# Scaling the attention by its inverse row sums on ScalarE instead of VectorE, with new order tables

### What is the reference?

```python
def _L1_gnn_ref(X, A, Wv, bv, aw, ab, Wk, bk):
    d = Wv.shape[1]
    Xw = X @ Wv + bv
    sj = Xw @ aw[:d, 0]
    si = Xw @ aw[d:, 0]
    e = jax.nn.leaky_relu(sj[:, None, :] + si[:, :, None] + ab[0], negative_slope=0.2)
    alpha_matrix = A * jnp.exp(e)
    transition = alpha_matrix / (jnp.sum(alpha_matrix, axis=-1, keepdims=True) + 1e-12)
    H = jnp.zeros(X.shape[:-1] + (d,), dtype=X.dtype)
    Xk = X
    for k in range(Wk.shape[0]):
        H = H + Xk @ Wk[k] + bk[k]
        Xk = jnp.einsum('bij,bjd->bid', transition, Xk)
    return jax.nn.relu(H)

# the whole: x is (128, 128, 256), adj (128, 128, 128)
h = jnp.maximum(_layernorm(x, axis=-1), 0.0)
x = x + _L0_gnn_ref(h, adj, L0_gnn_W)            # mean aggregation and a linear map
h = jnp.maximum(_layernorm(x, axis=-1), 0.0)
x = x + _L1_gnn_ref(h, adj, ...)                 # attention, two hops
h = jnp.maximum(_layernorm(x, axis=-1), 0.0)
x = x + _L2_gnn_ref(h, adj, ...)                 # hypergraph convolutions, hidden width 512
h = jnp.maximum(_layernorm(x, axis=-1), 0.0)
x = x + _L3_gnn_ref(h, adj, nodemask, ...)       # gate by a softmax over the nodes
```

### Which lines change?

The piece `transition` moves from VectorE's program to ScalarE's: an activation with the function Copy and the inverse row sums as scale, in place of a multiplication by a per-partition scalar. The tables of all five engines are new, with other orders and other distances (`back`), and the loop runs one step more. Two waits come with the new orders: `adjm` waits for the last reader of its slot, and `hidden` for the inverse degree.

```diff
--- before.py
+++ after.py
@@ -12,7 +12,7 @@
 P = 128
 SLOTS = 4
 EPS = 1e-5
-DEPTH = 9
+DEPTH = 10
 
 
 class Graph:
@@ -327,9 +327,9 @@
 
             def step(t, k):
 
-                for piece, back in ((load_gates, 0), (load_mask, 0), (load_scores, 0), (load_w1, 0),
-                    (load_bias, 0), (load_w2, 0), (load_hops, 0), (load_qk, 0), (load_v, 0),
-                    (load_rows, 1), (store, 9), (load, 0)):
+                for piece, back in ((load_gates, 0), (load_bias, 0), (load_scores, 0), (load_w2, 0),
+                    (load_w1, 0), (load_hops, 0), (load_qk, 0), (load_v, 0), (load_mask, 0), (store, 10),
+                    (load, 0), (load_rows, 2)):
                     if (g := in_flight(t, k, back, G)):
                         piece(g)
 
@@ -425,10 +425,10 @@
                     .then_inc(base_done, 1)
 
             def step(t, k):
-                for piece, back in ((base_x, 4), (rstd4, 5), (hidden_scale, 5), (degree_scale, 1),
-                    (shift0, 1), (rstd3, 6), (shift3, 6), (x1_bias, 3), (x1_sum, 2), (base_h2, 4),
-                    (base_beta, 4), (rstd1, 2), (shift1, 2), (rstd0, 0), (x2_sum, 3), (base_sum, 5),
-                    (rstd2, 3), (shift2, 3)):
+                for piece, back in ((shift0, 1), (x2_sum, 4), (rstd2, 4), (shift2, 4), (base_h2, 5),
+                    (rstd4, 5), (base_beta, 5), (rstd3, 6), (shift3, 6), (x1_sum, 2), (hidden_scale, 5),
+                    (base_sum, 5), (rstd0, 0), (degree_scale, 0), (x1_bias, 3), (rstd1, 2), (shift1, 2),
+                    (base_x, 4)):
                     if (g := in_flight(t, k, back, G)):
                         piece(g)
 
@@ -498,6 +498,7 @@
 
                 first_use(act, g, mask_in, 16)
                 loaded(act, adj_t_loaded, g)
+                wait(act, agg3_done, g.n - SLOTS + 1)
                 act.activation(adjm_t[:, g.s, :], adj_t[:, g.s, 0:N], ACT.Copy,
                                scale=mask_sb[:, g.n:g.n + 1]).then_inc(adjm_done, 1)
 
@@ -548,6 +549,10 @@
                 act.wait_ge(z_done, g.n + 1)
                 act.activation(z_exp[:], z_lin[:], ACT.Exp).then_inc(exp_done, 1)
 
+            def transition(g):
+                act.wait_ge(row_inv_done, g.n + 1)
+                act.activation(trans[:], alpha[:], ACT.Copy, scale=row_inv[:]).then_inc(trans_done, 1)
+
             def trans_copy(g):
                 act.wait_ge(trans_transposed, g.n + 1)
                 act.activation(trans_t[:], B1[:, 0:N], ACT.Copy).then_inc(trans_copied, 1)
@@ -590,11 +595,12 @@
                 act.activation(e_col[:], w_col[:], ACT.Exp, bias=neg_max[:]).then_inc(e_col_done, 1)
 
             def step(t, k):
-                for piece, back in ((hi_w1, 0), (edge_columns, 0), (hi_k10, 0), (hi_gates, 0), (hi_mv, 0),
-                    (hi_k2u, 0), (hi_w2, 0), (h1_hi, 2), (gb_copy, 1), (norm2, 3), (s_hi_copy, 1),
+                for piece, back in ((hi_w1, 0), (edge_columns, 0), (hi_gates, 0), (hi_k10, 0), (hi_w2, 0),
+                    (hi_mv, 0), (hi_k2u, 0), (l0_copies, 1), (h3_hi, 6), (trans_copy, 3), (q1_copy, 3),
+                    (edge_scale, 1), (sz_hi_copy, 5), (norm1, 2), (hidden_relu, 4), (h1_hi, 2),
+                    (gb_copy, 1), (adjm, 2), (t_copy, 6), (s_hi_copy, 1), (norm0, 0), (norm2, 3),
                     (g2s_copy, 2), (agg_scale, 1), (sh_hi_copy, 3), (scores, 2), (softmax, 6), (norm3, 5),
-                    (norm0, 0), (adjm, 2), (trans_copy, 2), (l0_copies, 0), (h3_hi, 5), (sz_hi_copy, 4),
-                    (q1_copy, 2), (hidden_relu, 3), (norm1, 1), (t_copy, 5), (edge_scale, 0)):
+                    (transition, 2)):
                     if (g := in_flight(t, k, back, G)):
                         piece(g)
 
@@ -810,10 +816,6 @@
                 dve.wait_ge(row_eps_done, g.n + 1)
                 dve.reciprocal(row_inv[:], row_eps[:]).then_inc(row_inv_done, 1)
 
-            def transition(g):
-                dve.wait_ge(row_inv_done, g.n + 1)
-                dve.tensor_scalar(trans[:], alpha[:], row_inv[:], None, ALU.mult).then_inc(trans_done, 1)
-
             def x2_relu(g):
                 first_use(dve, g, bias_done, 1)
                 dve.wait_ge(hop2_done, g.n + 1)
@@ -827,6 +829,7 @@
 
             def hidden(g):
                 first_use(dve, g, rows_in, 16 * 2)
+                dve.wait_ge(dinv_done, g.n + 1)
                 dve.wait_ge(w1_done, g.n + 1)
                 dve.scalar_tensor_tensor(r0[:], B2[:, 0:H], d_inv[:, g.s:g.s + 1], b1_rows[:],
                                          ALU.mult, ALU.add).then_inc(r0_done, 1)
@@ -883,16 +886,16 @@
                                          ALU.mult, ALU.add).then_inc(y_done, 1)
 
             def step(t, k):
-                for piece, back in ((fill_scores, 0), (scale_w2, 0), (lo_gates, 0), (fill_mv, 0),
-                    (scale_mask, 0), (sum_bias, 3), (x3_sum, 7), (stats3, 7), (si_add, 4), (mean3, 7),
-                    (s_sum, 3), (row_max, 8), (sh_lo_part, 5), (incidence, 1), (stats0, 1), (attention, 4),
-                    (attention_eps, 4), (node_clamp, 3), (softmax_inv, 8), (attention_inv, 4),
-                    (node_inv, 4), (transition, 4), (stats1, 3), (lo_mv, 4), (lo_k2u, 2), (node_rec, 3),
-                    (edge_inv, 2), (mean1, 3), (softmax_p, 8), (node_rho, 5), (result, 8), (h3_lo, 7),
-                    (h0_lo, 2), (edge_hi_part, 2), (edge_lo_part, 2), (hidden, 5), (mean0, 1),
-                    (sz_lo_part, 6), (x2_relu, 4), (stats4, 5), (stats2, 4), (edge_clamp, 1), (mean2, 4),
-                    (degree_clamp, 1), (lo_k10, 1), (lo_w2, 2), (degree_inv, 2), (h1_lo, 3), (mean4, 5),
-                    (gate, 7), (degree, 0), (gate_scale, 7), (lo_w1, 3)):
+                for piece, back in ((fill_scores, 0), (lo_gates, 0), (scale_w2, 0), (fill_mv, 0),
+                    (degree_inv, 2), (si_add, 4), (mean3, 7), (row_max, 8), (sh_lo_part, 5),
+                    (attention, 4), (node_clamp, 4), (attention_eps, 4), (softmax_inv, 8),
+                    (attention_inv, 4), (incidence, 1), (node_rec, 4), (softmax_p, 8), (node_rho, 5),
+                    (result, 8), (lo_mv, 6), (h3_lo, 7), (lo_k2u, 3), (stats1, 3), (mean1, 3), (h0_lo, 2),
+                    (hidden, 5), (degree, 0), (edge_clamp, 1), (stats0, 0), (edge_inv, 1), (x2_relu, 4),
+                    (sum_bias, 3), (sz_lo_part, 6), (edge_hi_part, 1), (stats2, 4), (mean2, 4), (h1_lo, 3),
+                    (lo_w2, 3), (scale_mask, 0), (stats4, 5), (gate, 7), (lo_w1, 2), (s_sum, 2),
+                    (gate_scale, 7), (mean4, 5), (mean0, 0), (x3_sum, 6), (stats3, 6), (degree_clamp, 0),
+                    (node_inv, 4), (edge_lo_part, 1), (lo_k10, 1)):
                     if (g := in_flight(t, k, back, G)):
                         piece(g)
 
@@ -1061,10 +1064,11 @@
 
             def step(t, k):
                 for piece, back in ((score_products, 0), (beta_product, 0), (score_weights, 0),
-                    (l0_aggregate, 1), (l3_spread, 6), (l2_smooth, 3), (l1_spread, 2), (l1_products10, 2),
-                    (l2_hidden, 3), (l1_transpose, 2), (l0_transposes, 0), (h3_transposes, 5),
-                    (l2_smooth_hidden, 4), (l1_hop1, 2), (l3_products, 5), (l1_hop2, 2), (l0_gates, 0),
-                    (l3_aggregate, 5), (h1_transposes, 1), (l0_incidence, 0), (l2_out, 4), (l1_product2, 1)):
+                    (l2_hidden, 4), (h3_transposes, 6), (l1_transpose, 3), (l2_smooth_hidden, 5),
+                    (l1_hop1, 3), (l3_products, 6), (l1_hop2, 3), (l3_aggregate, 6), (l0_gates, 1),
+                    (h1_transposes, 2), (l0_incidence, 1), (l2_out, 5), (l1_product2, 2),
+                    (l0_aggregate, 1), (l3_spread, 6), (l0_transposes, 0), (l2_smooth, 3), (l1_spread, 2),
+                    (l1_products10, 2)):
                     if (g := in_flight(t, k, back, G)):
                         piece(g)
```

### Where does the old version spend its time?

The page is one execution under the profiler, slowest core; times in us unless marked ns, Lnnn a source line. Parts: engine busy times, 40 slices in busy tenths (PEclk is TensorE's granted clock), DMA queues, the critical chain, the costliest instruction groups (busy, mean ns, idle before and its releaser), DMA issues.

```text
span 1638.8 us, 34227 instructions
## 1 busy us (share of the span) xinstructions
PE 1572.1 (96%) x9256; PEld 1341.2 (82%) x9256; DVE 1362.2 (83%) x5779; ACT 1145.4 (70%) x3211; POOL 1163.8 (71%) x2323
## 2 busy tenths in 40 slices
PE   5999999999999999999999999999999999999996
PEld 3788888888888888888888888888888888888885
DVE  3788888888888888888888888888888888888885
ACT  3677777777777777777777777777777777777763
POOL 2677777777777777777777777777777777777772
PEclk7999999999999999999999999999999999999998
DMA  4001111111111111101111111101101111110100
GB/s 133 27 30 39 31 30 39 31 30 38 33 30 36 33 30 36 34 30 34 36 30 33 37 30 33 37 30 32 38 30 32 38 30 31 40 30 30 36 11 16
DMA packets 78733, 56.81 MB, mean 35 GB/s; under 512 B 9168, under 2 KB 78160, under 8 KB 78544
## 3 DMA queue, kind: packets, MB, share of 16 engines
q1 hardware_dynamic: 78544, 54.63, 11.2%
HBM read 37.82 MB, written 16.78 MB: 33 GB/s over the span
## 4 chain that ended last, share of the span: by engine, by line
PE 72%; DVE 19%; issue 4%; ACT 4%; POOL 1%; SPq 0%; DMA 0%; DVEq 0%; POOLq 0%; ACTq 0%
PE bank L907 63%; DVE trans L815 6%; ACT sh_hi L564 3%; DVE stats L690 3%; PE bank L1000 2%; DVE alpha L802 2%; DVE inc_t L740 2%; PE bank L955 2%; PE bank L1044 2%; DVE d_inv L782 2%; PE bank L980 2%; DVE row_eps L807 1%; PE bank L1060 1%; DVE row_inv L811 1%; DVE e_inv L870 1%
## 5 line engine op out<-in xcount | busy, mean ns | idle before, releaser
L359 POOL TENSOR_TENSOR rstd<-mean_var,minus_half 128x1 f32<-128x1 f32 x640 | 353.8, 553 | 184.3 <-DVE mean_var L695 152.3
L488 ACT ACTIVATE h<-x,shift,rstd 128x256 f32<-128x256 f32 x384 | 228.0, 594 | 30.2 <-POOL shift L373 30.1
L690 DVE BATCH_NORM_STATS2 stats<-x 128x6 f32<-128x256 f32 x384 | 162.9, 424 | 39.0 <-POOL x L400 32.9
L907 PE MATMUL bank<-w_hi,h1t_hi 128*128 128x258 f32 (+1 forms) x512 | 184.6, 361 | 2.2 <-DVE h1t_lo L792 2.2
L907 PE MATMUL bank<-w_lo,h1t_hi 128*128 128x258 f32 (+1 forms) x512 | 173.1, 338 | 0.0
L907 PE MATMUL bank<-w_hi,h1t_lo 128*128 128x258 f32 (+1 forms) x512 | 172.7, 337 | 0.0
L400 POOL TENSOR_TENSOR x<-hop_max,x1b 128x256 f32<-128x256 f32 x128 | 95.0, 742 | 100.1 <-DVE hop_max L821 100.0
L907 PE MATMUL bank<-w_hi,sz_lo 128*128 128x256 f32 x512 | 143.6, 280 | 0.0
L907 PE MATMUL bank<-w_hi,sz_hi 128*128 128x256 f32 x512 | 143.5, 280 | 0.0
L907 PE MATMUL bank<-w_lo,sz_hi 128*128 128x256 f32 x512 | 143.3, 280 | 0.0
L412 POOL TENSOR_SCALAR base_r<-beta_w,rho 128x256 f32<-128x256 f32 x128 | 61.6, 482 | 109.9 <-DVE rho L787 109.6
(11 more groups left out here) (144 smaller groups left out, 5584.7 us busy)
## 6 DMA issues: line engine op xcount, KB each, us to landing
x_in<-x SPq DMA_DIRECT2D x128, 128.0 KB, 2.2
out<-y SPq DMA_DIRECT2D x128, 128.0 KB, 1.7
adj_t<-adj_tr SPq DMA_DIRECT2D x128, 64.0 KB, 1.8
adj_in<-adj SPq DMA_DIRECT2D x128, 64.0 KB, 1.9
w<-wk SPq DMA_DIRECT2D x3, 256.0 KB, 4.9
w<-w0t SPq DMA_DIRECT2D x2, 256.0 KB, 2.9
w<-w1t SPq DMA_DIRECT2D x1, 512.0 KB, 4.6
w_raw<-w2t SPq DMA_DIRECT2D x1, 512.0 KB, 4.7
```

The lines of the kernel that those rows point to most:

```text
L359: pool.tensor_tensor(r, mean_var[n][:, g.s, 1:2], minus_half[:], ALU.pow)\
L488: act.activation(dst, src, ACT.Relu, bias=shift[n][:, g.s:g.s + 1], scale=rstd[n][:, g.s:g.s + 1]).then_inc(done, 1)
L690: dve.bn_stats(stats[n][:, 0:6], src).then_inc(stats_done[n], 1)
L907: mm = pe.matmul(dst, a, b, start=start and i == 0, stop=stop and i == len(pairs) - 1, skip_group_check=not (start and stop))
```

### What were the times without the change?

| | |
|---|---|
| time, median of 3 runs | 1641.35 us (1640.29 to 1641.39) |
| the profiled execution: time, span | 1640.56 us, 1638.8 us |
| busy: TensorE | 1572.1 us (96%) |
| busy: VectorE | 1362.2 us (83%) |
| busy: ScalarE | 1145.4 us (70%) |
| busy: GpSimd | 1163.8 us (71%) |
| chain that ended last | TensorE 72%, VectorE 19%, ScalarE 4%, issue 4% |
| L815, the scaling on VectorE | 128 times, 106.4 us, 832 ns mean, 6% of the chain |

### Faster or slower?

New time over old: 0.9633, so faster.

The changed kernel takes 1580.77 us (median of 4 runs, 1579.61 to 1581.57) against 1641.03 us before: 60.3 us less, ratio 0.9633 with a 95% interval of 0.9616 to 0.9649.

What follows compares the result with a forecast made beforehand. TensorE was taken to bound the kernel; removing its 0.41 us stall in about 126 graphs saves 52 us, giving 1590 us at best, and a few us kept back make 1594 us, 8 times in 10 between 1582 and 1620.

Steps and rivals of the forecast that it cites:

- TensorE bounds the kernel and loses time at one place: TensorE busy 97.88 us in 100; nearly all loss at the scaled attention's transpose (L1000), waiting for VectorE's scaling (L815).
- 0.41 us lost a graph, 52 us in all: Transpose of the scaled attention could start at 800.60, started at 801.01; 0.41 us times about 126 graphs saves 52 us.
- A few us kept back for new waits and for filling and draining: Allowance above 1590 us for small new waits where chains lose 0.41 us of slack, and for filling and draining: 1594 us.
- the best case: Whole kernel with the 52 us stall removed and nothing kept back: 1590 us at best.
- The change takes 0.84 us off VectorE and gives ScalarE 0.39 us, and the tables bring the input earlier: Scaling moves from VectorE (0.84 us) to ScalarE (some 0.39 us); new tables bring input earlier, TensorE asks later: no wait.
- Strongest way to be slower: ScalarE passes the delay on: ScalarE's queue meets the inverse late and delays TensorE's copies; at 0.5 us a graph about 1653 us; slower 0.07.

### Why was the prediction right in direction and too small in size?

**The cause of the gain.** TensorE limits this kernel, and before the change it waited in nearly every graph for one input: the scaled attention. The scaling on VectorE ran beside an addition of GpSimd, took 840 ns in 126 of the 128 graphs, and came too late. In two graphs no GpSimd instruction ran beside it, and there it took 0.29 us. One graph in the trace of the kernel before, VectorE, GpSimd and TensorE:

```profile
787.80 0.83 DVE L815 TENSOR_SCALAR trans<-alpha,row_inv 128x128 f32<-128x128 f32 x1
...
787.83 0.73 POOL L418 TENSOR_TENSOR base_h<-x2b,h 128x256 f32<-128x256 f32 x1
...
788.08 0.39 PE L907 MATMUL bank<-w_hi,sh_lo 128*128 128x512 f32 x1
...
788.69 0.33 PE L1000 MATMUL bank<-ident,trans 128*128 128x128 f32 x1 [0.23 <-DVE trans L815]
788.86 0.38 PE L955 MATMUL bank<-ident,h 128*128 128x128 f32 x2
```

The scaling ends at 788.63, just behind the addition (788.56), and TensorE goes on at 788.69. In the changed kernel the scaled attention is there 0.57 us before TensorE comes to it (807.89, 808.46). With only GpSimd's addition moved behind another piece, the kernel took 1587.3 us instead of 1641 us, and the scaling 275 ns. With only the form of the scaling changed, so that it also writes a row sum, it took 1583.0 us. With only the new orders, and the scaling still on VectorE, it took 1584.0 us. Each of these three removes the stall, and TensorE, without a pause, sets a floor that they and the changed kernel all reach: 11.79 to 11.82 us a graph. The change removed the same stall, 0.439 us a graph over 127 graphs, 55.7 of the 59.0 us between the spans.

The Trainium skill, "SBUF — State Buffer", section "Who interferes with whom", says that VectorE's instruction with a scalar can take a port pair that it shares with GpSimd, that whichever starts first holds it for the whole instruction, and that the form which also writes out its accumulator doesn't enter that mode. By that rule, the trace agrees on which instructions collide: 840 ns beside GpSimd's addition, 275 ns without it, 333 ns in the form with a sum. It doesn't show who was first: by the records the scaling starts 0.01 to 0.02 us ahead of the addition in those 126 graphs, and yet it is the scaling that ends late, 0.08 to 0.09 us behind the addition. That a port is what they share, no run here shows. The same section says that ScalarE never waits for another engine's port; here its scaling took 385 to 404 ns in all 128 graphs of the changed kernel, and 392 to 405 ns with the move alone, where the addition ran beside it in 126 graphs.

**"TensorE bounds the kernel and loses time at one place": right.** Idle weight loads at the transpose of the scaled attention fell from 84.7 us to 0.3 us, and TensorE's busy time in a stretch of 100 us rose from 97.88 to 100.00 us, at a granted clock of 1.00 both times.

**"0.41 us lost a graph, 52 us in all": right in kind, too small in size.** This is the main term, and it was mis-sized. I read the loss in one graph, from when the transpose could have started to when it did. Over all graphs the transpose started 0.62 us (median) behind the matmul before it, where it starts 0.23 us behind without a wait, so the wait costs 0.39 us. What I left out is the restart. After the pause the next transposes start 0.17 us behind this one (788.69 to 788.86); where the scaling is in time, in the form with a row sum, the same pair is 0.11 us apart (797.97 to 798.08). Together that is 0.39 + 0.06 = 0.45 us. The distance from graph to graph gives 12.253 - 11.814 = 0.439 us, and over 127 graphs 55.7 us for my 52.

**"A few us kept back for new waits and for filling and draining": wrong, and with the wrong sign.** This is the step that failed. To the 1590 us that 1641 less the 52 gave I added 4 us, with no row behind them. No new wait of TensorE appeared in the steady state, and filling and draining became 3.3 us shorter: the first scaling starts 1.5 us earlier, and what follows the last is 1.8 us shorter. The earlier start goes with the new orders (41.5 and 41.7 us in the two kernels that have them, 43.0 to 46.2 in the five with the old ones); the shorter end doesn't (37.9 and 39.3 against 36.8 to 39.9), and its cause stays open. The 4 us that I added, these 3.3 us and the 3.7 us of the term above make 11.0 of the 13.2 us by which 1594 us missed; the last 2.2 us lie in rounding, in the median before and in the difference between span and time. I called 1590 us the best case, and it was none: the range went to 1582 us, 8 us below it, and 1580.8 us lies 9 us below it.

**"The change takes 0.84 us off VectorE and gives ScalarE 0.39 us, and the tables bring the input earlier": both true, but they aren't worth the same.** The move alone, with the old orders, took 1618.2 us, 22.6 us less than before. The orders alone gave 56.7 us: with them the scaling, still on VectorE, took 403 ns and was done 0.71 us before TensorE came to it. In the changed kernel the move on top of the orders is worth about 3 us: 1580.8 against 1584.0 us, with intervals of the two ratios that overlap (0.9616 to 0.9649, 0.9636 to 0.9665), so this small part isn't settled.

**"Strongest way to be slower: ScalarE passes the delay on": it exists, and the new orders avoid it.** With the move alone, ScalarE didn't stand still. The scaling simply pushed the first norm of the newest graph back by 0.4 us, and TensorE waited at that norm's transposes (53.8 us of idle weight loads). With that norm ahead of the scaling and the fourth norm behind it, the kernel took 1591.9 us. So the passed-on delay was real, but it ate part of the gain and didn't turn it into a loss: the move alone takes 12.084 us a graph, 0.27 us above the changed kernel, and gains 0.17 us of the 0.44.

**What the prediction didn't ask:** why a multiplication of 128 elements in each partition takes 0.84 us. It took the number as a property of the engine. The spread of the scaling's times, 285 to 845 ns, and GpSimd's addition beside it already pointed to a collision.

### What carries over to other kernels?

When one short instruction on the path has a minimum far below its median, look at what the other engines do at that moment before moving it. Here another form of the instruction, or two exchanged entries in another engine's table, gave nearly all that the larger change gave. When work moves to another in-order engine, look at what stands behind it there and who waits for it: the stall goes to that piece unless it too has slack. And where one stall is all that keeps the limiting engine from being full, read the gain as the distance from unit to unit, with the stall and the restart behind it, and keep nothing back without a row that shows it.

### What did the runs show of the hardware that was not expected?

- A pause of TensorE costs more than its idle time. In the graph around 801 us the records show 0.24 us of idle in front of the transpose; the starts of the matmuls show 0.41 us, since the matmul before still drains, and the next start comes another 0.06 us late.
- Collisions with GpSimd didn't vanish with the change. In the kernel after, a conversion of 2 elements in each partition (L763) takes 331 ns in the mean, and took 159 ns before. In the graph below it ends right behind an addition of GpSimd. Nothing on TensorE's path waits for it:

```profile
800.56 0.74 POOL L400 TENSOR_TENSOR x<-hop_max,x1b 128x256 f32<-128x256 f32 x1 [0.38 <-DVE hop_max L823]
...
800.99 0.33 DVE L763 CAST edge<-adj_t 128x2 fp32r<-128x2 f32 x1
```

- VectorE could be busy 90.85 us in 100 with TensorE at 100.00, in the kernel with the new orders alone. The share of an engine said nothing on whether it was in the way; what counted was whether one result of it came before TensorE asked. And part of that busy time was itself such a collision: a product of two single columns (L788) had a median of 717 ns there and 146 ns in the changed kernel. In the graph below it ends right behind another addition of GpSimd (809.63 and 809.66):

```profile
808.91 0.72 POOL L424 TENSOR_TENSOR base<-base_h,base_r 128x256 f32<-128x256 f32 x1
...
808.94 0.72 DVE L788 TENSOR_TENSOR rho<-s_sums,d_inv 128x1 f32<-128x1 f32 x1
```
